# A one-layer ViT kernel: half-row loads for all nine tiles, GpSimd norm chains rewritten, tile work moved between engines, every engine's order new

### What is the reference?

```python
p = img2patches(x, 16, 16)                       # (32, 36, 768)
h = layernorm((layernorm(p) * g1 + b1) @ W + b)  # 768 -> 192, then ln2 with g2, b2
# attention along the image axis, 12 heads of 16, for each of the 36 patches
q, k, v = split(_layernorm(h) @ in_proj.T + bias)
attn = softmax(normalize(q) @ normalize(k).T * exp(min(logit_scale, log 100)))
h = h + (attn @ v * head_scale) @ out_w.T + out_b
# feed-forward with quantized activations and ternary weights
x_q = activation_quant(rmsnorm(_layernorm(h)) * g_in)        # scale = 127 / max|.|
up, gate = split(x_q @ weight_quant(w_in).T)                 # 192 -> 2 * 512
y_q = activation_quant(rmsnorm(silu(gate) * up) * g_out)
h = h + y_q @ weight_quant(w_out).T                          # 512 -> 192
```

### What was edited?

x comes in as half rows (three patches wide) for all nine tiles, 36 transfers in place of 24 half-row and 36 one-patch transfers, and SyncE no longer waits for a part of x ahead of the other loads. The copy of x out of its half rows, which tiles 0 to 5 had on ScalarE, is now made for all nine: on VectorE for tiles 1 and 2, on ScalarE for the others. The normalized input of qkv (`xh`) of tiles 0 to 2 is made on VectorE. On GpSimd `ve4`, `c5` and `r5` are gone: constants are folded into the statistics, into `gin_s` and into the scale of `ysq`, and a new `e5` (a power of -4) takes part in `ms5`. GpSimd's `yy` is made for tiles 0 to 3, VectorE's for 4 to 8; `yw` of tile 8 is on VectorE. All engines' lists of calls are new.

```diff
-UP_COPIED = (2, 4, 6, 7)
-UP_READ = (0, 1, 3, 5, 8)
+XH_ON_DVE = (0, 1, 2)
+COPIED_ON_DVE = (1, 2)
+COPIED_ON_ACT = (3, 4, 5, 6, 7, 8)
+WEIGHED_ON_DVE = (8,)
+UP_COPIED = (0, 1, 2, 3)
+UP_READ = (4, 5, 6, 7, 8)
...
-        xs = sb("xs", [P, 2, C, PS, PS * WT])
-        xs_rest = sb("xs_rest", [P, T - G, C, PS, PS])
+        xs = sb("xs", [P, 3, C, PS, PS * WT])
...
             load_half_rows(sp, 0, 2, (0, 1), ld_x2)
-            sp.wait_ge(ld_x1, 16 * 4)
             sp.dma_start(b_emb_bc[:, :], b_emb.partition_broadcast(P)).then_inc(ld_bemb, 16)
...
             for c in range(C):
-                load_half_rows(sp, 1, c, (0, 1, 2, 3), ld_xg)
+                load_half_rows(sp, 1, c, (0, 1, 2, 3), ld_xg0)
+            for c in range(C):
+                load_half_rows(sp, 2, c, (0, 1, 2, 3), ld_xg1)
             sp.dma_start(gin_bc[:, :], g_in.partition_broadcast(P)).then_inc(ld_gin, 16)
             sp.dma_start(gout_bc[:, :], g_out.partition_broadcast(P)).then_inc(ld_gout, 16)
-            for t in range(G, T):
-                load_rest(sp, t)
...
-            def ve4_(t):
+            def s4_(t):
                 pool.wait_ge(mv4_ok, t + 1)
-                nc.gpsimd.tensor_scalar(ve4[:, t, :], mv4[:, t, 1:2], LN_EPS * RMS_EPS / (1.0 + RMS_EPS), (1.0 + RMS_EPS) * (Q_EPS / QMAX) ** 2,
-                                        ALU.add, ALU.mult).then_inc(ve4_ok, 1)
-
-            def s4_(t):
-                pool.wait_ge(ve4_ok, t + 1)
-                nc.gpsimd.tensor_tensor(out=s4[:, t, :], in0=ve4[:, t, :], in1=mhalf[:, :], op=ALU.pow).then_inc(s4_ok, 1)
+                nc.gpsimd.tensor_tensor(out=s4[:, t, :], in0=mv4[:, t, 1:2], in1=mhalf[:, :], op=ALU.pow).then_inc(s4_ok, 1)
+
+            def gsc_():
+                pool.wait_ge(ld_gin, 16)
+                nc.gpsimd.tensor_scalar(gin_s[:, :], gin_bc[:, :], QUANT_GAIN, 1.0, ALU.mult, ALU.mult).then_inc(p_gsc, 1)
...
-            def c5_(t):
+            def e5_(t):
...
-                nc.gpsimd.tensor_scalar(c5[:, t, :], f_h[:, t, :], f_h[:, t, :], 2.0 / FF ** 0.5, ALU.mult, ALU.mult).then_inc(c5_ok, 1)
+                nc.gpsimd.tensor_tensor(out=e5[:, t, :], in0=f_h[:, t, :], in1=mfour[:, :], op=ALU.pow).then_inc(e5_ok, 1)
...
             def ms5_(t):
                 pool.wait_ge(ysq_ok, t + 1)
-                nc.gpsimd.tensor_scalar(ms5[:, t, :], ssy[:, t, :], RMS_EPS, None, ALU.add).then_inc(ms5_ok, 1)
-
-            def r5_(t):
+                pool.wait_ge(e5_ok, t + 1)
+                nc.gpsimd.tensor_scalar(ms5[:, t, :], e5[:, t, :], E5_GAIN, ssy[:, t, :], ALU.mult, ALU.add).then_inc(ms5_ok, 1)
+
+            def s5_(t):
                 pool.wait_ge(ms5_ok, t + 1)
-                nc.gpsimd.tensor_tensor(out=r5[:, t, :], in0=ms5[:, t, :], in1=mhalf[:, :], op=ALU.pow).then_inc(r5_ok, 1)
-
-            def s5_(t):
-                pool.wait_ge(r5_ok, t + 1)
-                nc.gpsimd.tensor_scalar(s5[:, t, :], r5[:, t, :], c5[:, t, :], FF ** 0.5 * QMAX / Q_EPS, ALU.mult, ALU.mult).then_inc(s5_ok, 1)
+                nc.gpsimd.tensor_tensor(out=s5[:, t, :], in0=ms5[:, t, :], in1=mhalf[:, :], op=ALU.pow).then_inc(s5_ok, 1)
...
-                act.wait_ge(c5_ok, t + 1)
                 wait_all(act, freed)
-                nc.scalar.activation(junk[:, :], yy[:, t % 3, :], ACT.Square, scale=c5[:, t, :], accum_out=ssy[:, t, :]).then_inc(ysq_ok, 1)
+                nc.scalar.activation(junk[:, :], yy[:, t % 3, :], ACT.Square, scale=Y_GAIN, accum_out=ssy[:, t, :]).then_inc(ysq_ok, 1)
...
+            def xpd(t):
+                for c in range(C if t < WT else 0):
+                    dve.wait_ge(ld_x[c], 16 * 4)
+                if t >= WT:
+                    dve.wait_ge(ld_xg[t // WT - 1], 16 * 4 * C)
+                nc.vector.tensor_copy(xp[:, t % 3, :, :, :], x_tile(t)).then_inc(xpd_ok, 1)
...
+            def xhd(t):
+                dve.wait_ge(rs3_ok, t + 1)
+                nc.vector.tensor_scalar(xh[:, t % 3, :], h_all[:, t, :], mv3[:, t, 0:1], rs3[:, t, :], ALU.subtract, ALU.mult).then_inc(xhd_ok, 1)
...
+            def ywd(t):
...
+                nc.vector.tensor_tensor(out=yw[:, t % 3, :], in0=yy[:, t % 3, :], in1=gout_bc[:, :], op=ALU.mult).then_inc(ywd_ok, 1)
```

The end of GpSimd's list, of the last tiles:

```diff
-            r5_(5); c5_(6); an4_(7); f_h_(7); s5_(5); yyp(6); yw_(6); ms5_(6); an5_(5); ve4_(8); s4_(8); c5_(7)
-            an4_(8); r5_(6); yyp(7); s5_(6); f_h_(8); yw_(7); ms5_(7); c5_(8); r5_(7); f2_(5); s5_(7); yw_(8)
-            an5_(6); ms5_(8); f2_(6); r5_(8); s5_(8); an5_(7); f2_(7); an5_(8); f2_(8)
+            f2_(1); f2_(2); f2_(3); yw_(5); ms5_(5); an4_(7); f_h_(7); s5_(5); an5_(4); e5_(7); yw_(6); s4_(8)
+            f2_(4); ms5_(6); s5_(6); an4_(8); yw_(7); f_h_(8); ms5_(7); s5_(7); an5_(5); an5_(6); an5_(7); f2_(5)
+            f2_(6); e5_(8); ms5_(8); s5_(8); f2_(7); an5_(8); f2_(8)
```

More of the change, by code:

```diff
@@ L35 @@
 LOW = 16384.0
+NORM_EPS4 = LN_EPS * RMS_EPS / (1.0 + RMS_EPS)
+QUANT_GAIN = QMAX / Q_EPS / (1.0 + RMS_EPS) ** 0.5
+Y_GAIN = Q_EPS / (QMAX * FF ** 0.5)
+E5_GAIN = RMS_EPS * (Q_EPS / QMAX) ** 2 / 4.0
 RSQRT_BITS = 1596981248.0
@@ L38 @@
 NORM_SCALE = 7.142061302335728
-UP_COPIED = (2, 4, 6, 7)
-UP_READ = (0, 1, 3, 5, 8)
+VAR_ON_DVE = tuple(range(T))
+XH_ON_DVE = (0, 1, 2)
+XH_ON_ACT = (3, 4, 5, 6, 7, 8)
+COPIED_ON_DVE = (1, 2)
+COPIED_ON_ACT = (3, 4, 5, 6, 7, 8)
+WEIGHED_ON_DVE = (8,)
+WEIGHED_ON_POOL = (0, 1, 2, 3, 4, 5, 6, 7)
+UP_COPIED = (0, 1, 2, 3)
+UP_READ = (4, 5, 6, 7, 8)
 def vit_layer(nc, x, ln1_g, ln1_b, w_emb, b_emb, ln2_g, ln2_b, w_in_proj, b_in_proj, logit_scale,
@@ L94, in vit_layer @@
         mhalf = sb("mhalf", [P, 1])
+        mfour = sb("mfour", [P, 1])
         mround = sb("mround", [P, 2])
@@ L165, in vit_layer @@
         ld_x0, ld_x1, ld_x2 = ld_x
-        ld_rest = [sem(f"ld_rest{k}") for k in range(T - G)]
-        ld_xg, ld_emb, ld_g1, ld_bemb, ld_ln2, ld_ls, ld_gin, ld_gout, ld_qkv, ld_o, ld_wi, ld_wo, stored = (
-            sem(n) for n in ("ld_xg", "ld_emb", "ld_g1", "ld_bemb", "ld_ln2", "ld_ls", "ld_gin", "ld_gout", "ld_qkv", "ld_o",
+        ld_xg = [sem(f"ld_xg{k}") for k in range(2)]
+        ld_xg0, ld_xg1 = ld_xg
+        ld_emb, ld_g1, ld_bemb, ld_ln2, ld_ls, ld_gin, ld_gout, ld_qkv, ld_o, ld_wi, ld_wo, stored = (
+            sem(n) for n in ("ld_emb", "ld_g1", "ld_bemb", "ld_ln2", "ld_ls", "ld_gin", "ld_gout", "ld_qkv", "ld_o",
                              "ld_wi", "ld_wo", "stored"))
@@ L173, in vit_layer @@
          p_abs_i, p_abs_o, p_sum, p_mean, p_inv, p_wo1, p_wi1, p_wo2, p_wi2, p_woT, p_woE, p_wiT, p_wiE, p_fac,
[L174 to L179, removed]
+         xp0_ok, xp_ok, xpd_ok, bst1_ok, mv1_ok, rs1_ok, xTl_ps, xTh_ps, xTl_ok, xTh_ok, h0_ps, h0s_ok, ms2_ok,
+         rs2_ok, hg_ok, h_ok, bst3_ok, mv3_ok, rs3_ok, nm3_ok, xh_ok, xhd_ok, xhT_ps, xhT_ok, qkv_ps, sq_ok, vx_ok,
+         ss_ok, ssm_ok, ng_ok, nw_ok, nv_ok, np0_ok, np1_ok, np2_ok, np3_ok, qkn_ok, qT_ok, kT_ok, s_ps, mx_ok,
+         sm_ok, pr_ok, pT_ok, o_ps, rsum_ok, on_ok, oT_ps, oT_ok, a_ps, h2_ok, bst4_ok, mv4_ok, s4_ok, p_gsc, xc_ok,
+         ax4_ok, ri4_ok, qs4_ok, an4_ok, f_h_ok, e5_ok, xq_ok, xqT_ps, xqT_ok, ff_ps, th_ok, yg_ok, up_ok, yyp_ok,
+         yy_ok, ysq_ok, yw_ok, ywd_ok, ms5_ok, s5_ok, ax5_ok, ri5_ok, qs5_ok, an5_ok, f2_ok, yq_ok, yqT_ps, yqT_ok,
+         o2_ps, out_ok) = (
             sem(n) for n in (
@@ L183, in vit_layer @@
                 "p_abs_i p_abs_o p_sum p_mean p_inv p_wo1 p_wi1 p_wo2 p_wi2 p_woT p_woE p_wiT p_wiE p_fac "
[L184 to L190, removed]
+                "xp0_ok xp_ok xpd_ok bst1_ok mv1_ok rs1_ok xTl_ps xTh_ps xTl_ok xTh_ok h0_ps h0s_ok ms2_ok "
+                "rs2_ok hg_ok h_ok bst3_ok mv3_ok rs3_ok nm3_ok xh_ok xhd_ok xhT_ps xhT_ok qkv_ps sq_ok vx_ok "
+                "ss_ok ssm_ok ng_ok nw_ok nv_ok np0_ok np1_ok np2_ok np3_ok qkn_ok qT_ok kT_ok s_ps mx_ok "
+                "sm_ok pr_ok pT_ok o_ps rsum_ok on_ok oT_ps oT_ok a_ps h2_ok bst4_ok mv4_ok s4_ok p_gsc xc_ok "
+                "ax4_ok ri4_ok qs4_ok an4_ok f_h_ok e5_ok xq_ok xqT_ps xqT_ok ff_ps th_ok yg_ok up_ok yyp_ok "
+                "yy_ok ysq_ok yw_ok ywd_ok ms5_ok s5_ok ax5_ok ri5_ok qs5_ok an5_ok f2_ok yq_ok yqT_ps yqT_ok "
+                "o2_ps out_ok").split())
         def qk_slots(s):
@@ L235, in x_flat, with x_rows @@
         def x_flat(t):
-            tile = xp[:, t % 3] if t < G else xs_rest[:, t - G]
-            return tile.rearrange("p c r w -> p (c r w)")
+            return xp[:, t % 3].rearrange("p c r w -> p (c r w)")
+        def x_rows(t):
+            return x_tile(t).rearrange("p c r w -> p (c r) w")
         def x_half(t, n):
-            if t < G:
-                return x_tile(t).rearrange("p c r w -> p (c r) w")[:, 24 * n:24 * (n + 1), :]
-            return x_flat(t)[:, 384 * n:384 * (n + 1)]
+            return x_rows(t)[:, 24 * n:24 * (n + 1), :]
         def load_emb(eng, s):
@@ L253, in load_half_rows @@
             for j in js:
+                h, half = (j, g) if g < 2 else (WHOLE + j % 2, j // 2)
```

(99 more changed lines are left out.)

128 lines of the change are left out of this document (42 added, 86 removed).

### What did one profiled run look like?

How to read it: one execution, slowest core, us unless ns; L and a number is a source line. 1 busy time by engine, 2 the same in 40 slices (tenths; PEclk the granted TensorE clock), 3 DMA queues, 4 the chain that set the end, 5 groups by cost and what they waited for, 6 DMA issues and landing times.

```text
span 132.6 us, 4843 instructions
## 1 busy us (share of the span) xinstructions
PE 114.3 (86%) x1910; PEld 93.0 (70%) x1910; DVE 103.7 (78%) x333; ACT 82.0 (62%) x180; POOL 77.5 (58%) x190
## 2 busy tenths in 40 slices
PE   6999497999999989999999995998996778579851
...
DVE  0454487569799899999989999969999998853831
ACT  0017627997779344686545676378985668676860
POOL 4000074694433476355833878866787988898850
...
DMA  4999996975745561000000000000010001201022
...
DMA packets 37323, 7.78 MB, mean 59 GB/s; under 512 B 33266, under 2 KB 36723, under 8 KB 37300
## 3 DMA queue, kind: packets, MB, share of 16 engines
...
## 4 chain that ended last, share of the span: by engine, by line
PE 30%; SPq 22%; POOL 16%; DVE 9%; issue 7%; DMA 7%; ACT 4%; ACTq 2%; POOLq 0%; DVEq 0%
SPq L262 10%; SPq L254 9%; PE bank L731 5%; DMA xs<-in_x_dram 4%; PE bank L750 4%; POOL yw L427 4%; PE bank L751 4%; PE bank L774 4%; PE bank L810 3%; PE bank L762 3%; DMA xs_rest<-in_x_dram 2%; POOL r L435 2%; PE bank L791 2%; POOL yy L416 2%; DVE ssm L963 2%
## 5 line engine op out<-in xcount | busy, mean ns | idle before, releaser
L731 PE MATMUL bank<-w_emb_c,xT 128*128 128x192 f32 x108 | 19.5, 330 | 1.5 <-DVE bias_raw L878 1.4
L731 PEld LDWEIGHTS bank<-w_emb_c,xT 128*128 128x128 f32 x108 | 17.4, 190 | 2.2 <-issue 1.9
L642 PE MATMUL bank<-ones 128*128 128x128 f32 x92 | 15.2, 317 | 1.9 <-POOL ones L311 1.2
L642 PEld LDWEIGHTS bank<-ones 128*128 128x128 f32 x92 | 13.6, 225 | 2.4 <-POOL ones L311 1.2
L360 POOL TENSOR_TENSOR rs<-mv,mhalf 128x1 f32<-128x1 f32 x9 | 5.1, 569 | 14.7 <-DVE mv L929 14.7
L427 POOL TENSOR_TENSOR yw<-yy,gout_bc 128x512 f32<-128x512 f32 x9 | 11.4, 1270 | 1.7 <-DVE yy L1067 1.5
L750 PE MATMUL bank<-w_qkv,xhT 97*128 97x384 f32 (+1 forms) x36 | 12.4, 427 | 0.0
L751 PE MATMUL bank<-w_qkv,xhT 96*128 96x384 f32 (+1 forms) x36 | 11.7, 405 | 0.0
L810 PE MATMUL bank<-wi_t,xqT 96*128 96x512 bf16 x36 | 11.0, 436 | 0.1
L604 ACT ACTIVATE junk<-yy,c 128x512 f32<-128x512 f32 x9 | 6.5, 720 | 5.8 <-DVE yy L1067 2.4
L774 PEld LDWEIGHTS bank<-vx,pT 32*32 32x32 f32 x864 | 8.1, 104 | 2.6 <-DVE pT L1017 1.6
...
## 6 DMA issues: line engine op xcount, KB each, us to landing
...
```

Source lines behind the costliest of these rows:

```text
L642: nc.tensor.matmul(spare_bank, ones[:, :], ones[:, :], start=True, stop=True)
L731: mm = nc.tensor.matmul(emb_bank, xT[:, t % 3, P * k:P * (k + 1)], w_emb_c[:, 3 * (k % 2) + k // 2, :], start=(k == 0), stop=(k == KF - 1))
```

### What were the times without the change?

| what | value |
|---|---|
| time, median of 3 runs (lowest to highest) | 135.56 us (134.46 to 136.32) |
| the profiled execution: its time, its span | 134.34 us, 132.6 us |
| busy: TensorE, VectorE, ScalarE, GpSimd | 86%, 78%, 62%, 58% |
| mean granted TensorE clock | 0.971 |
| DMA packets, moved | 37323 (33266 under 512 B), 7.78 MB |
| chain that ended last: TensorE, SyncE's queue, GpSimd, VectorE | 30%, 22%, 16%, 9% |
| `fill` and `warm_` matmuls (L642) | 92, 15.2 us busy |
| VectorE `yg` over 128x512 (L1062), one | 678 ns |

### Faster or slower?

Run time went down by 5.2%.

The changed kernel takes 127.04 us (median of 4 runs, 125.94 to 128.55), the kernel before 135.42 us beside it: a ratio of 0.9483, 95% interval 0.9413 to 0.9554. The gain is 7.0 us by the ratio (135.42 x 0.0517) and 8.4 us between the medians, in both readings over twice the 3.3 us that were forecast. The profiled execution of the kernel after is one of its longer ones, 128.55 us with a span of 126.8 us, so the traces show only 5.8 us of it.

What follows compares the result with a forecast made beforehand. The prediction saw weights and the first tile bounding the start, nearly full TensorE the middle, and waits through GpSimd the end. It summed 135.56 - 0.8 + 0.5 - 3.0 = 132.3 us, range 128.8 to 137.0 us.

Steps and rivals of the forecast that it cites:

- front: Up to about 16 us: without the gate the embedding's bias is issued earlier, less two new VectorE copies; -0.8 us.
- middle: TensorE and VectorE nearly full: earlier loads buy little, added copies and inputs on ScalarE and VectorE cost something; +0.5 us.
- tail: From about 101 us, waits run through GpSimd: three wide products move to VectorE, norm chain changes; -3.0 us.
- Roughly 4.5 us freed: End of the kernel: time freed, with 3.8 us of it GpSimd's yy of tiles 6, 7 and yw of 8.
- Take back some 1.5 us: End of the kernel: VectorE and the chain of out, yq and ff2 take back 1.5 us of the freed time.
- a 0.27 us product: Norm chain at the end: one product of 0.27 us goes between the sum of squares and the quantizer.
- The bias wait of 1.7 us: Start of the kernel: VectorE's wait for the embedding's bias, 1.7 us, which issuing the bias earlier can take away.
- The later loads are waited for only briefly: Middle of the kernel: later loads end sooner with 24 issues fewer, but little waiting depends on them; within +0.5 us.
- The other side: Tile 0's x 2 us late, fuller VectorE delaying TensorE 3 us, new orders returning nothing: 138.5 us; slower by over 2%, 0.17.

### Why was the prediction wrong?

The forecast was 132.3 us, faster, as the sum of a front (-0.8 us), a middle (+0.5 us) and a tail (-3.0 us) on 135.56 us. The kernel took 127.04 us, below the range of 128.8 to 137.0.

**The main cause was named rightly, and its size depends on the lists.** The forecast took most of the gain from GpSimd's tail: two `yy` and one `yw` products of 128x512 moved to VectorE and a shorter norm chain. This relief of GpSimd is the main cause. With GpSimd's old work put back into the changed kernel the time was 133.22 us, no faster than before (ratio 1.0004 instead of 0.9483, 5.2% or 7.0 us of 135). Given to the old lists (with the new loads) the same relief is worth 2.1%, 2.8 us (ratios 0.9894 and 0.9686, medians 133.66 and 130.48 us). That is about the -3.0 us of the forecast, which was in effect the value in the old lists.

**The step that failed is "I count +0.5 us for the middle".** It held that where TensorE and VectorE are full little can be won, and the new lists had no term in the sum. In place of a loss, the new lists gained 2.0%, 2.7 us, once GpSimd was relieved (ratios 0.9686 with the old lists and 0.9483 with the new, the loads being new in both). TensorE's real work up to 100 us was the same in the traces before and after (84.2 and 84.0 us), and yet the last tile's attention was summed 3.8 us sooner (109.7 as against 113.5 us). About 1.5 us of that belong to a stretch of lowered clock in the trace before (0.50 from 83.9 to 87.3 us) and 2.3 us to the new lists: with the old lists, the new loads and the relieved GpSimd that moment is at 112.0 us. Which of the new orders does it was not tried; one that can be seen is that the last tile's qkv now stands ahead of the first tile's ff2. What part the copies and inputs of tiles 0 to 2 on VectorE have in it was not tried either.

**The sum also took the terms to be additive, and they are not.** New lists with GpSimd's old work gained nothing (ratio 0.9894 with the old lists, 1.0004 with the new, which also put two more `yy` on GpSimd). GpSimd had 13.5 us of work behind the last attention sum, where the changed kernel has 8.1, and swallowed the lead. With the relief in the old lists, and the new loads, the gain was 3.1% (4.3 us of 135.56), against the 3.3 us forecast for the whole change.

**The tail's "-3.0 us" was somewhat small for this kernel.** From the last attention sum to the last output sum the stretch fell from 16.6 to 12.9 us, 3.7 us. "Roughly 4.5 us freed" was right: GpSimd's work in that stretch fell from 12.6 to 8.1 us. "Take back some 1.5 us" was too much in the new lists (0.8 us) and right in the old ones (the stretch fell from 16.3 to 14.1 us while GpSimd's work in it fell by 3.7 us). In the changed kernel the three products alone are worth 3.1 us of that stretch and the norm chains, put at a 0.27 us product, 1.7 us. The kernel after gives back 1.7 us at the very end, which the forecast did not see: its last outputs come 1.1 to 1.5 us apart, with four stores each (SyncE has two of the last one's), and SyncE's issues, 0.46 us apart, run on 2.7 us behind the last sum instead of 0.8.

**The front, -0.8 us, did not come.** The bias wait of 1.7 us did go away (the bias is ready at 14.2 us instead of 16.0), but the embedding of tile 0 starts only 0.3 us sooner (15.9 against 16.2 us), and tile 0's sum of squares ends 3.1 us later (32.7 against 29.6 us). Overlooked was the feed-forward weight `wi_raw`, which is loaded while the half rows of x come in. It lands 12.9 us after its issue instead of 8.1, and so it does in every run with the new loads (11.9 to 13.0 us, against 8.1 to 8.7 with the old). ScalarE's new list reads it ahead of a copy of tile 2 that TensorE waits for, so ScalarE idles 2.8 us, and then TensorE 1.9 us for ScalarE:

```profile
22.39 1.48 ACT L503 ACTIVATE yw<-wi_raw 128x1536 f32<-128x1536 f32 x1 [2.82 <-DMA wi_raw<-in_L_ffn_w_in_dram]
24.38 0.46 PE L749 MATMUL bank<-ident,xh 128*96 128x128 f32 x2 [1.92 <-ACT xT L548]
```

After that idle the granted clock is 0.50 from 24.6 to 28.0 us. That accounts for part of the delay only: with GpSimd's old work in the new lists the clock stayed at 1.00 there, and the same sum still ended at 30.9 us, 1.3 us later than before. All of the new loads in the old lists gave a ratio of 0.9894, 1.4 us; in the trace tile 0's embedding starts 1.0 us sooner for them (15.1 us), and nothing of that is left at tile 6 (its qkv ends at 78.2 against 78.1 us). "The later loads are waited for only briefly" was true of the old lists and not a property of the loads: with the old loads in the new lists VectorE waited 5.8 us for tile 6, and the kernel took 135.07 us. The loads are a condition of the new lists more than a gain.

**The other side** (first x late by 2 us, VectorE holding TensorE up by 3 us, 138.5 us) did not happen: the copies of tile 0 ended 0.7 us later than before, and VectorE was fuller (9.91 us of 10 at 60 to 70 us) with TensorE at 10.00. A load did come late with the new loads, but it was a weight. The 138.5 us is not what its terms add up to either: 135.56 + 2 + 3 is 140.6 us, or 137.6 us with the tail's -3.0.
